# Softmax heads in a function of their own: unrolled groups, half-height products, selections for the causal mask

**Profile.** The page is one execution under the profiler, slowest core; times in us unless marked ns, Lnnn a source line. Parts: engine busy times, 40 slices in busy tenths (PEclk is TensorE's granted clock), DMA queues, the critical chain, the costliest instruction groups (busy, mean ns, idle before and its releaser), DMA issues. The chain is left out here.

```text
span 1170.6 us, 17153 instructions
## 1 busy us (share of the span) xinstructions
PE 815.3 (70%) x5453; PEld 494.1 (42%) x5506; DVE 660.4 (56%) x1838; ACT 526.6 (45%) x738; POOL 256.4 (22%) x472
## 2 busy tenths in 40 slices
PE   3598837796337878999958888734489877446650
PEld 1355424633123348577832332322245544346640
DVE  5777566503765444211268787388676736636753
ACT  3466613220149843432135766423267643128850
POOL 0423026000133011000032220110232103165442
PEclk9799979599669998899968999875699998677875
DMA  7000000000000001011000000000000000435512
GB/s 273 1 2 1 1 1 1 0 1 1 0 1 1 0 1 37 28 36 36 9 1 1 1 0 1 1 0 1 0 1 2 1 1 1 145 79 135 172 37 65
DMA packets 20475, 31.42 MB, mean 27 GB/s; under 512 B 2676, under 2 KB 11892, under 8 KB 20056
## 3 DMA queue, kind: packets, MB, share of 16 engines
q1 hardware_dynamic: 18424, 26.50, 7.0%
q0 software_dynamic: 1984, 4.07, 1.7%
HBM read 27.48 MB, written 3.08 MB: 26 GB/s over the span
## 5 line engine op out<-in xcount | busy, mean ns | idle before, releaser
L637 ACT ACTIVATE l_attn_probs<-psum 128x1024 f32<-128x1024 f32 (+3 forms) x256 | 195.9, 786 | 106.4 <-PE psum L568 65.9
L670 DVE TENSOR_REDUCE l_attn_maxes<-psum 128x1 f32<-128x512 f32 (+2 forms) x320 | 189.3, 631 | 63.0 <-PE psum L545 39.3
L541 PE MATMUL psum<-l_attn_kT,l_attn_qT 128*128 (+4 forms) x366 | 108.2, 341 | 18.1 <-DVE l_attn_maxes L670 12.1
L501 PE MATMUL psum<-ident_bf,l_attn_stack 128*128 128x128 bf16 x704 | 60.1, 235 | 79.2 <-DVE l_attn_stack L458 54.5
L583 PE MATMUL psum<-l_attn_probs,l_attn_v_now 128*32 128x512 f32 (+3 forms) x1024 | 105.6, 485 | 5.7 <-DVE l_attn_probs L708 4.5
L564 PE MATMUL psum<-l_attn_q2T,l_attn_kT 128*128 128x512 bf16 (+3 forms) x358 | 94.7, 326 | 3.1 <-ACT l_attn_probs L637 1.2
L138 POOL TENSOR_TENSOR rstd<-var_eps,minus_half 128x4 f32<-128x4 f32 x24 | 24.6, 1023 | 307.3 <-DVE var_eps L124 307.3
L644 ACT COPY l_attn_kT<-psum 64x1024 bf16<-64x1024 bf16 (+1 forms) x64 | 64.4, 1006 | 60.6 <-PE psum L501 59.5
L501 PEld LDWEIGHTS psum<-ident_bf,l_attn_stack 128*128 128x128 bf16 x704 | 46.6, 105 | 98.3 <-issue 79.2
L146 PE MATMUL psum<-constants,x_normed 128*128 128x128 f32 x96 | 30.2, 461 | 79.7 <-DVE x_normed L129 79.7
L156 ACT COPY x_normed_T<-psum 128x512 f32<-128x512 f32 x24 | 14.0, 585 | 127.7 <-PE psum L146 127.7
(11 more groups left out here) (317 smaller groups left out, 1648.7 us busy)
## 6 DMA issues: line engine op xcount, KB each, us to landing
l_ffn_w_up<-in_l_up SPq DMA_DIRECT2D x31, 256.0 KB, 3.6
l_ffn_w<-in_l_w SPq DMA_DIRECT2D x16, 256.0 KB, 2.8
l_ffn_w_down<-in_l_down SPq DMA_DIRECT2D x31, 129.0 KB, 3.8
w_l_ffn<-in_l_ffn SPq DMA_DIRECT2D x1, 1474.0 KB, 15.7
constants<-in_consts SPq DMA_DIRECT2D x1, 1366.0 KB, 7.0
l_ffn_y<-l_ffn_answers SPq DMA_DIRECT2D x2, 512.0 KB, 4.7
w_context<-in_context SPq DMA_DIRECT2D x1, 792.0 KB, 11.4
w_l_ffn<-in_l_ffn SPq DMA_DIRECT2D x1, 768.0 KB, 16.3
```

The source lines that it names most:

```text
L501: last = pe.transpose(transposed(bank)[:, pair, t * P:(t + 1) * P], stack[p][:, t, slot + 2 * pair:slot + 2 * pair + 2, :], core.ident_bf)
L541: last = pe.matmul(out, queries_of(g, h // 2, slice(qt * P, (qt + 1) * P)), keys_of(g, h % 2, h // 2, slice(None), slice(0, width)), start ...
L637: act.activation(probs[kt % 2][:, 2 * pair:2 * pair + 2, q_from:SEQ], src, ACT.Exp if softmax else ACT.Square, scale=cfg.scale).then_inc(e ...
L670: dve.tensor_reduce(maxes[:, qt, h:h + heads], core.bank[i % 2][:, 0:heads * width].rearrange("p (h w) -> p h w", h=heads), AXIS.X, ALU.ma ...
```

**Timings so far.**

| what | value |
|---|---|
| median of 3 runs | 1171.35 us (1170.91 to 1173.07) |
| the profiled execution's own time / its span | 1172.58 us / 1170.6 us |
| mean granted TensorE clock | 0.846 |
| TensorE busy | 815.3 us (70%) |
| VectorE busy | 660.4 us (56%) |
| ScalarE busy | 526.6 us (45%) |
| GpSimd busy | 256.4 us (22%) |
| exponentials and squares, L637, ScalarE | 195.9 us in 256 |
| maxima, L670, VectorE | 189.3 us in 320 |

**Reference program.**

```python
# layer 3 (layer 0 has other projections and the same mask; layer 2 has no mask)
score = jnp.einsum('bhqd,bhkd->bhqk', Q, K) / scale
causal = jnp.tril(jnp.ones((1, 1, seq, seq), dtype=jnp.float32))
score = score - 10000000000.0 * (1.0 - causal)
score = score - jnp.max(score, axis=-1, keepdims=True)
weights = jax.nn.softmax(score, axis=-1)
attn = jnp.einsum('bhqk,bhkd->bhqd', weights, V)
merged = jnp.transpose(attn, (0, 2, 1, 3)).reshape(batch, seq, dim)
```

**Modification.** Softmax self-attentions get a function of their own without hardware loops: the eight groups are written out, with constant addresses. The keys have one copy, without the zeroed halves; a product of scores takes 64 rows at the row position of its head. Where a step of query-major scores holds two heads, they are those of one row half. The key-side mask product goes, and GpSimd zeroes the masked part of the probabilities of each key tile by a selection behind the exponential; the values wait for it. The stacking of the keys moves from VectorE to GpSimd. The squaring layer keeps the old function under a new name.

```diff
-def self_attention_heads(core, cfg, qk, v, attn):
+def square_heads(core, cfg, qk, v, attn):
...
+def softmax_heads(core, cfg, qk, v, attn):
...
+        kT = sbuf("kT", [P, 3, 2, SEQ], BF16)
+        qT = sbuf("qT", [P, 3, 2, SEQ], BF16)
+        q2T = [sbuf(f"q2T{i}", [P, 2, SEQ], BF16) for i in range(2)]
...
+        def score_steps():
+            steps = []
+            for qt in range(TPB):
+                width = (qt + 1) * P if cfg.causal else SEQ
+                heads = [[h] for h in range(GH)] if width > BANK // 2 else [[half, 2 + half] for half in range(2)]
+                steps += [(qt, some, width) for some in heads]
+            return steps
...
+        def rows_of(half):
+            return slice(half * STACK, (half + 1) * STACK)
...
+        def keys_on_pool(pool, g):
+            pool.wait_ge(pool_chain.handle, pool_chain.at(g * SPLIT))
+            if g >= 2:
+                pool.wait_ge(k_ps.handle, k_ps.at(g - 1))
+            stack_keys(pool, g % 2, parts, stack_k)
+        def queries_on_pool(pool, g):
+            if g >= 2:
+                pool.wait_ge(q2_ps.handle, q2_ps.at(g - 1))
+            stack_queries(pool, g % 2, parts, stack_q)
+        def take_v(pool, g):
+            if g >= 2:
+                pool.wait_ge(pv_done.handle, pv_done.at((g - 1) * TPB))
+            pool.tensor_copy(v_now[g % 2][:, :, :, 0:DH], v[:, g, :, :].rearrange("p t (h d) -> p t h d", d=DH))\
+                .then_inc(v_ready.handle, 1)
+        def mask_weights(pool, g, u):
+            kt, pair = divmod(u, 2)
+            pool.wait_ge(exp_done.handle, exp_done.at(g * U + u + 1))
+            at = probs[kt % 2][:, 2 * pair:2 * pair + 2, kt * P:(kt + 1) * P]
+            pool.affine_select(at, at, [[0, 2], [1, P]], ALU.is_ge, 0.0, base=0, channel_multiplier=-1)\
+                .then_inc(masked.handle, 1)
+        def pool_group(pool, g):
+            if g + 2 <= LAST:
+                keys_on_pool(pool, g + 2)
+            for u in range(U):
+                if cfg.causal:
+                    mask_weights(pool, g, u)
+                if u == 1 and g + 2 <= LAST:
+                    queries_on_pool(pool, g + 2)
+                if u == 2 and g + 1 <= LAST:
+                    take_v(pool, g + 1)
+                if 3 <= u < 3 + SPLIT and g + 3 <= LAST:
+                    split_on_pool(pool, g + 3, u - 3)
...
+        def scores(pe, g, i):
+            qt, heads, width = score_steps()[i]
+            if i == 0:
+                pe.wait_ge(k_ready.handle, k_ready.at(g + 1))
+                pe.wait_ge(q_ready.handle, q_ready.at(g + 1))
+            if g > 0 or i >= 2:
+                pe.wait_ge(max_done.handle, max_done.at(g * S + i - 1))
+            for n, h in enumerate(heads):
+                pair, half = divmod(h, 2)
+                out = core.bank[i % 2][:, n * width:(n + 1) * width]
+                last = pe.matmul(out, qT[rows_of(half), g % 3, pair, qt * P:(qt + 1) * P],
+                                 kT[rows_of(half), g % 3, pair, 0:width], start=True, stop=not cfg.causal,
+                                 tile_position=(half * STACK, 0))
+                if cfg.causal:
+                    last = pe.matmul(out[:, width - P:width], core.ident_bf, core.mask_q, start=False, stop=True)
+            last.then_inc(s_done.handle, 1)
+        def scores_T(pe, g, u):
+            kt, pair = divmod(u, 2)
+            if u == 0:
+                pe.wait_ge(q2_ready.handle, q2_ready.at(g + 1))
+            if g > 0 or u >= 2:
+                pe.wait_ge(exp_done.handle, exp_done.at(g * U + u - 1))
+            q_from = first_query(kt)
+            for half in range(2):
+                last = pe.matmul(core.bank[2 + 2 * (u % 2) + half][:, 0:SEQ - q_from],
+                                 kT[rows_of(half), g % 3, pair, kt * P:(kt + 1) * P],
+                                 q2T[g % 2][rows_of(half), pair, q_from:SEQ], start=True, stop=True,
+                                 tile_position=(half * STACK, 0))
+            last.then_inc(st_done.handle, 1)
+        def values(pe, g, kt):
+            if cfg.causal:
+                pe.wait_ge(masked.handle, masked.at(g * U + 2 * kt + 2))
+            else:
+                pe.wait_ge(exp_done.handle, exp_done.at(g * U + 2 * kt + 2))
+            if kt == 0:
+                pe.wait_ge(v_ready.handle, v_ready.at(g + 1))
+                if g > 0:
+                    pe.wait_ge(o_copied.handle, o_copied.at(g))
+            q_from = first_query(kt)
+            for h in range(GH):
+                last = pe.matmul(core.bank[6][32 * h:32 * h + 32, q_from:SEQ], v_now[g % 2][:, kt, h, :],
+                                 probs[kt % 2][:, h, q_from:SEQ], start=kt == 0, stop=kt == TPB - 1,
+                                 tile_position=(0, 32 * h))
+            last.then_inc(pv_done.handle, 1)
...
+        def copy_keys(act, g):
+            act.wait_ge(k_ps.handle, k_ps.at(g + 1))
+            act.copy(kT[:, g % 3, :, :], transposed(7)).then_inc(k_ready.handle, 1)
...
+                for n in range(SPLIT):
+                    split_on_pool(pool, 1, n)
+                keys_on_pool(pool, 1)
+                queries_on_pool(pool, 1)
+                take_v(pool, 0)
+                for n in range(SPLIT):
+                    split_on_pool(pool, 2, n)
+                for g in range(GROUPS):
+                    pool_group(pool, g)
...
-        self_attention_heads(core, cfg, qk, v, attn)
+        (square_heads if cfg.kind == "square" else softmax_heads)(core, cfg, qk, v, attn)
```

More of the change, by code:

```diff
@@ L843, in self_attention_heads, with sbuf, first_query, steps_at @@
     dve_chain.close(CHAINED + (GROUPS * SHIFT_CHAINED if softmax else 0))
+def softmax_heads(core, cfg, qk, v, attn):
+    nc, sig = core.nc, core.sig
+    stack_k, stack_q, k_ps, q_ps = sig("sa_stack_k"), sig("sa_stack_q"), sig("sa_k_ps"), sig("sa_q_ps")
+    k_ready, q_ready = sig("sa_k"), sig("sa_q")
+    s_done, max_done, shift = sig("sa_scores"), sig("sa_max"), sig("sa_shift")
+    q2_ps, q2_ready, st_done = sig("sa_q2_ps"), sig("sa_q2"), sig("sa_scores_T")
+    exp_done, masked, pv_done = sig("sa_exp"), sig("sa_masked"), sig("sa_pv")
+    o_copied, o_ps, o_done = sig("sa_o_copied"), sig("sa_o_ps"), sig("sa_o_done")
+    pool_chain, dve_chain, filled = sig("pool_chain"), sig("dve_chain"), sig("sa_filled")
+    inv_done, v_ready = sig("sa_inv"), sig("sa_v")
+    first_k, first_q = sig("sa_first_stack_k"), sig("sa_first_stack_q")
+    SPLIT, SHIFT_CHAINED = 4, 3
+    U = 2 * TPB
+    S = 12 if cfg.causal else 16
+    QUERY_PARTS = PARTS + 1
+    LAST = GROUPS - 1
+    EARLY = 4
+    TURN_AT = U - EARLY // 2
+    OUTPUT_AT, KEYS_AT, QUERIES_AT = 1, 2, 4
+    with ExitStack() as ctx:
+        def sbuf(name, shape, dt=F32):
+            return ctx.enter_context(nc.sbuf_tensor(f"{cfg.name}_{name}", shape, dt))
+        stack = [sbuf(f"stack{i}", [P, TPB, SLOTS, STACK], BF16) for i in range(2)]
+        parts = sbuf("parts", [P, 3, TPB, SLOTS, DH], BF16)
+        rest = sbuf("rest", [P, TPB, SLOTS, DH])
+        first_parts = sbuf("first_parts", [P, 3, TPB, SLOTS, DH], BF16)
+        first_rest = sbuf("first_rest", [P, TPB, SLOTS, DH])
+        v_now = [sbuf(f"v_now{i}", [P, TPB, GH, 32]) for i in range(2)]
+        kT = sbuf("kT", [P, 3, 2, SEQ], BF16)
+        qT = sbuf("qT", [P, 3, 2, SEQ], BF16)
+        q2T = [sbuf(f"q2T{i}", [P, 2, SEQ], BF16) for i in range(2)]
+        maxes = sbuf("maxes", [P, TPB, GH])
+        shift_rest = sbuf("shift_rest", [P, TPB, GH])
+        probs = [sbuf(f"probs{i}", [P, GH, SEQ]) for i in range(2)]
+        oT = sbuf("oT", [P, SEQ])
+        inv = sbuf("inv", [P, TPB, GH])
+        def score_steps():
[5 more added lines that the diff above has]
+            return steps
+        def first_query(kt):
+            return kt * P if cfg.causal else 0
+        def steps_at(g, u):
+            if u >= TURN_AT:
+                return [(g + 2, i) for i in range(2 * (u - TURN_AT), 2 * (u - TURN_AT + 1))] if g + 2 <= LAST else []
+            first, last = [EARLY + n * (S - EARLY) // (TURN_AT - 1) for n in (u - 1, u)]
+            return [(g + 1, i) for i in range(first, last)] if g + 1 <= LAST else []
+        def rows_of(half):
+            return slice(half * STACK, (half + 1) * STACK)
+        def transposed(bank):
+            return core.bank[bank][:, :].bitcast(BF16).rearrange("p (a s) -> p a s", a=2)
+        def split_step(engine, n, g, parts, rest):
+            src = qk[:, g, :, :].rearrange("p t (s d) -> p t s d", d=DH)
+            h, m, lo = parts[:, 0], parts[:, 1], parts[:, 2]
+            if n == 0:
+                return engine.tensor_copy(h, src)
+            if n == 1:
+                return engine.tensor_tensor(rest[:, :, :, :], src, h, ALU.subtract)
+            if n == 2:
+                return engine.tensor_copy(m, rest[:, :, :, :])
+            return engine.tensor_tensor(lo, rest[:, :, :, :], m, ALU.subtract)
+        def stack_keys(engine, p, parts, done):
```

(216 more changed lines are left out.)

**Estimate beforehand.** TensorE's in-order queue was taken to set the pace, with VectorE's 12.5 us a floor for unmasked groups. Savings of 18 us causal, 18 us unmasked and 6 us at starts made 42 us: likeliest 1130 us, between 1108 and 1158.

**Outcome.** The edit cost 2.0% of the run time.

The changed kernel takes 1193.82 us (median of four runs, 1190.54 to 1199.35) against 1171.13 us for the kernel before: a ratio of 1.0199, 95% interval 1.0148 to 1.0249. It is slower by about 23 us, where 41 us less were forecast; the interval leaves open only whether that is more or less than 2%. The profiled execution took 1197.08 us, with a span of 1195.3 us and a mean granted clock of 0.809 (0.846 before).

The account below looks back on a forecast made before the run.

Parts of the forecast that it names:

- the saving in the causal layers: TensorE's queue in a causal group: key-side mask products 0.9 us, half of the transposed scores 1.1 us; up to 2 us.
- The forecast of 1.1 us off each of 16 causal groups: Causal softmax layers: 1.1 us less per group, since latencies between engines fill part of the saving; 18 us in all.
- The forecast of 2.2 us off each unmasked group: Softmax layer without mask: 2.2 us off each of 8 groups, 18 us in all, from over 3 us of savings.
- up to 1.7 had been named for each: Unmasked group on TensorE: transposed scores 1.7 us if row halves run together, alternating query scores perhaps up to another 1.7.
- The forecast of 2 us off each start: Three starts, where zeroing and the double key copy go: 2 us less at each, 6 us in all.
- The feared slow selection on GpSimd: Causal groups: at 1.3 us a selection, GpSimd needs 16 us a group, time 1193 us; slower at all: chance 0.09.
- whether two row halves run together: Score products on TensorE: if both row halves really run together, half of the transposed scores' time goes, 1.1 us causal.

**Why the prediction was wrong.**

Main cause. The change makes the query-major scores 64 rows high, each alone in its row half, and in the causal layers each one followed by a 128-row mask product. Under such a stream TensorE was held at 1.2 GHz, though it was busy nearly all the time: until 83 us of the span in the first causal layer and until 916 us in the last, where the kernel before reached 2.4 GHz at about 45 and 853 us. With all score products put back to 128 rows over zero-padded keys, and everything else of the change kept, the kernel took 1162.58 us against 1193.82; with the query-major ones alone put back it took 1159.14. A kernel of nothing but products showed it by itself: one row half alone stayed at 1.2 GHz for 60 us, half and full height in turn for 71 us, while pairs in both halves rose to 2.4 GHz some 5 us after their start, as full-height products did. What lets the clock rise in the end in the changed kernel isn't shown.

Where the loss lies. A group is measured here from the last of VectorE's small instructions that make its shift to that of the next. Between the profiles of the kernels before and after (spans of 1170.6 and 1195.3 us) there are 24.7 us. The first shift of layer 0 comes 3.4 us later; the next two groups of layer 0 take 11.4 us more and the next three of layer 3 17.1 us more: these are the groups at half clock. The other nine causal distances take the same as before, within 0.1 us in sum. Layer 2 gives 4.2 us back from its first shift to its last, and 3.0 us come back elsewhere. Against the kernel with 128-row scores (span 1161.9 us) there are 33.4 us: 3.9 up to the first shift of layer 0, 26.6 in the same five groups, 2.0 between layer 2's last shift and layer 3's first, 2.5 in the other causal groups, 0.5 elsewhere, and 2.2 given back in layer 2.

What the Trainium skill says on it: "TensorE: Matmul & The Clock Gate", section "What's actually happening", ties the higher clock to TensorE having been busy. The trace doesn't agree for one row half: busy records weren't enough, and 40 us of full busy time there were granted 0.50 of the clock throughout.

The step that failed was the saving in the causal layers: products taken away would free up to 2 us of TensorE's queue in each causal group, and 1.1 us of the group's time. It took the queue times of full-height products at 2.4 GHz for a queue that would mix heights, and took the granted clock for a given. The runs showed the five groups at half clock some 28.5 us longer in sum, and the other nine no shorter.

- The mask product that stays, and the change of height around it, weren't priced. Neighbours of different height start 0.155 us apart, of equal height 0.055: over some 32 changes about 3 us of the queue in a causal group by estimate, more than the 2 us taken away. The Trainium skill states this in "TensorEngine Tiling (Array Packing)", section "Key Properties": changing the tiling mode drains TensorE. The trace agrees, with 0.10 us for each change at 2.4 GHz.
- The forecast of 1.1 us off each of 16 causal groups: at full clock they gave nothing. The group that the prediction took lasted 13.15 us, but those beside it 12.9. Steady groups went from 13.0 in the mean to 12.97, the last of a stage from 12.0 to 12.4, and the last four of layer 3 take 51.3 us in both kernels. TensorE is busy for 12.3 us of a steady one. Even with 128-row scores, where no change of height is left and the 0.9 us of key-side mask products are gone, they last 12.88. TensorE is then busy for only 10.9 us and waits 1.35 us for the shifted queries' stack in each group, and VectorE's four shift instructions take 1.61 us in place of 0.82, beside GpSimd's work. The 0.8 us is the likely give-back: moving GpSimd's splitting of the parts by one place shortened the four by 0.11 us and the group by 0.11, but the kernel's time not at all (1163.68 us), so the size of the rest is only argued. The Trainium skill, "SBUF — State Buffer", section "Summary: rules for kernel authors", has it that of a VectorE instruction with two SBUF inputs and a GpSimd one that reads SBUF the later waits until the other has finished; the 0.63 us of the last shift instruction for 0.23 alone fits. The first and third, with one SBUF input, were stretched too, to 0.35 us for 0.20.
- The forecast of 2.2 us off each unmasked group: right in kind, too large in size. Groups went from 15.8 to 14.6 us, 1.2 us. Putting the query-major scores back to 128 rows gave 15.02, all of them 15.47, so each of the two is worth 0.45 us, where up to 1.7 had been named for each. But the first group of that layer ran at half clock too, 16.5 us for 13.7 before.
- The forecast of 2 us off each start: the first shift of layer 0 came at 53.5 us for 50.1 before, 3.4 us later, for the same reason as the rest: with 128-row scores it came at 49.6 us. What the zeroing and the double copy cost there was not measured by itself, since that kernel has them back.
- The feared slow selection on GpSimd didn't come: 0.41 us each, as a cast of that size, and GpSimd is busy for 8.3 us of a 12.9 us group where 8.8 us were forecast. Without selections the kernel took 1188.12 us (median of three runs, 1181.67 to 1192.95), still 17 us more than the kernel before. That 1193 us had been named for a slow selection is chance.
- The prediction left open whether two row halves run together. They do: 280 products in 33.0 us, for 140 full-height ones in 32.7.

**What to carry to other kernels.**

Half-height products pay where two of them run together in the two row halves; one between full-height ones costs 0.10 us at each change of height, and one that runs alone or in such a mixture can keep TensorE at half clock for tens of microseconds, here from the start of a stage on. Rows filled with zeros kept the clock up and cost nothing in the causal groups (12.88 us for 12.97) and 0.9 us in a group without mask (15.47 for 14.58), so a padded full-height product can be the faster one. Before a sum of saved TensorE time is believed, ask whether the new stream still raises the clock, and which chain is left when TensorE gets free: 0.9 us less of mask products gave 0.3 us a group, with all products at 128 rows (62.9 us for 64.3 over five groups).

**What the hardware showed that was not expected.**

A single row half in use holds the clock at 1.2 GHz although TensorE's busy share is 100% (60 us in the kernel of products; with heights mixed from 858 to 916 us in layer 3, where it was busy nearly all the time), and the time varies more from run to run than with full height: the changed kernel's runs spread over 9 us and those without selections over 11 us, those with 128-row scores over 3 us, and the kernel without the query-side mask, half-height too, over 17 us in ten runs, from 1155.12 us with a mean clock of 0.828 to 1172.13 with 0.802. That it is the moment of the rise that varies is likely from this, and not shown run by run. Without the query-side mask the clock fell again in mid-layer, to 0.60 in the window from 884 to 888 us, with TensorE busy for 2.24 of 4 us in the window ahead; later groups of the same kernel have such a window too (2.46 us from 896 to 900) and no fall, so why it fell isn't settled. VectorE's 128x16 instructions, of 0.18 to 0.23 us, stretched to between 0.25 and 0.63 us beside GpSimd instructions on SBUF.
